# A five-layer graph attention kernel on Trainium2: layer tables kept in processing order, with plain transfers for a tile's own rows

**Profile.** One profiled execution on the slowest core, in us unless ns is written; L12 is line 12 of the kernel. 1 busy time (PEld: TensorE's weight loads), 2 busy tenths in 40 slices (PEclk: granted clock), 3 DMA queues, 4 the chain that ended last, 5 costly groups with the idle time before them and its releaser, 6 DMA issues.

```text
span 4982.6 us, 77265 instructions
## 1 busy us (share of the span) xinstructions
PE 4029.1 (81%) x16447; PEld 2917.9 (59%) x16447; DVE 3032.9 (61%) x7282; ACT 2048.5 (41%) x5310; POOL 2543.4 (51%) x3685
## 2 busy tenths in 40 slices
PE   6999966899993899995577888883899999456676
PEld 3555533455551456663577888882899999222222
DVE  4124517666665776665756566656776666466676
ACT  0101103444441344552455666661334444255666
POOL 4760016744434764444565454544764443466665
PEclk9999988999996999997788999996999999555555
DMA  5323324444223444323555554443554432365644
GB/s 186 104 89 105 122 82 133 149 146 132 94 88 107 147 151 145 108 97 102 167 177 177 173 179 144 146 145 107 166 173 157 133 100 92 121 201 191 201 153 143
DMA packets 191849, 689.06 MB, mean 138 GB/s; under 512 B 57324, under 2 KB 58476, under 8 KB 191584
## 3 DMA queue, kind: packets, MB, share of 16 engines
q0 software_dynamic: 160400, 601.34, 37.4%
q1 hardware_dynamic: 31200, 85.63, 5.0%
HBM read 559.55 MB, written 232.17 MB: 159 GB/s over the span
## 4 chain that ended last, share of the span: by engine, by line
PE 41%; DVE 22%; issue 16%; POOL 9%; DMA 7%; ACT 3%; DVEq 2%; POOLq 1%; ACTq 0%; SPq 0%
PE zps L385 27%; PE zps L381 11%; POOL near L646 6%; DVE acc L1082 3%; DMA near<-z_rows,gidx 3%; DVE stats L1178 3%; DMA node_tab<-stage 3%; PE tps L443 3%; DVE acc L1080 3%; DVE acc L1175 1%; DVE near L1073 1%; ACT h L546 1%; DVE e_s L1039 1%; DVE mean_var L1181 1%; DMA z_rows<-zout,sidx 1%
## 5 line engine op out<-in xcount | busy, mean ns | idle before, releaser
L646 POOL DMA_INDIRECT near<-z_rows,gidx x1000 | 1184.9, 1185 | 458.8 <-issue 257.3
L385 PE MATMUL zps<-whole_odd,whole_turned 128*128 128x396 f32 x3792 | 1290.6, 501 | 67.7 <-DVEq L873 34.4
L385 PEld LDWEIGHTS zps<-whole_odd,whole_turned 128*128 128x128 f32 x3792 | 720.4, 192 | 597.7 <-issue 52.4
L381 PE MATMUL zps<-halves_odd,halves_turned 128*128 128x348 f32 x4266 | 758.8, 341 | 171.2 <-DVE halves_turned L1198 169.3
L381 PEld LDWEIGHTS zps<-halves_odd,halves_turned 128*128 128x128 f32 x4266 | 737.1, 204 | 182.3 <-issue 180.1
L565 ACT ACTIVATE whole_turned<-tps,bias_t 128x128 f32<-128x128 f32 x1580 | 433.9, 378 | 796.1 <-PE tps L443 795.8
L381 PE MATMUL zps<-halves_even,halves_turned 128*128 128x386 f32 x3792 | 706.8, 346 | 34.1 <-DVE halves_turned L1198 34.1
L381 PEld LDWEIGHTS zps<-halves_even,halves_turned 128*128 128x128 f32 x3792 | 683.6, 193 | 38.5 <-issue 38.5
L385 PE MATMUL zps<-whole_even,whole_turned 128*128 128x386 f32 x1896 | 641.9, 496 | 31.9 <-DVE whole_turned L1195 31.9
L486 ACT ACTIVATE zout<-zps 128x792 f32<-128x792 f32 (+2 forms) x395 | 337.0, 853 | 688.5 <-PE zps L385 656.9
L1073 DVE TENSOR_TENSOR near<-near,w_s 128x1536 f32<-128x1536 f32 (+4 forms) x237 | 533.8, 2252 | 112.6 <-DVE w_s L1058 74.3
(11 more groups left out here) (195 smaller groups left out, 4580.4 us busy)
## 6 DMA issues: line engine op xcount, KB each, us to landing
z_rows<-zout SPq DMA_DIRECT2D x79, 396.0 KB, 3.4
whole_turned<-in_x_tiles SPq DMA_DIRECT2D x79, 384.0 KB, 3.2
near<-z_rows,gidx POOLq DMA_INDIRECT x1000
whole_even<-in_L_gnn_W SPq DMA_DIRECT2D x2, 3072.0 KB, 17.6
z_rows<-zout,sidx POOLq DMA_INDIRECT x316, 3.4
whole_odd<-in_L_gnn_W SPq DMA_DIRECT2D x2, 2304.0 KB, 12.4
whole_even<-in_L_gnn_W POOLq DMA_DIRECT2D x1, 3072.0 KB, 13.4
whole_odd<-in_L_gnn_W SPq DMA_DIRECT2D x1, 3072.0 KB, 12.2
```

The source lines that it names most:

```text
L381: mm = pe.matmul(zps[:, T.par, g, 0:L.cols], left, right, start=(c == 0 and k == 0), stop=(c == L.kc - 1 and k == 2))
L385: mm = pe.matmul(zps[:, T.par, g, 0:L.cols], hT[:, T.par, c * P:(c + 1) * P], w_sb[a][:, c, g * L.cols:(g + 1) * L.cols], start=(c == 0), ...
L646: pool.indirect_dma_start(out=target, out_offset=None, in_=table, in_offset=bass.IndirectOffsetOnAxis(ap=index, axis=0), bounds_check=ROWS ...
```

**Starting point.**

| | before |
|---|---|
| median time, us | 4978.98 |
| span of the profiled execution, us | 4982.6 |
| TensorE (PE) busy | 4029.1 us, 81% |
| VectorE (DVE) busy | 3032.9 us, 61% |
| ScalarE (ACT) busy | 2048.5 us, 41% |
| GpSimd (POOL) busy | 2543.4 us, 51% |
| GpSimd gathers of `z` rows into `near` | 1000, 1184.9 us busy, 1185 ns mean |
| GpSimd scatters of `z` | 316, 358.2 us busy, 1134 ns mean |
| plain store of a `z` tile by SyncE (first products), issue to landing | 3.4 us median |

**Task.**

```python
def gat_layer(x, W, attn_l, attn_r, bias, src, dst, heads, dim):
    z = (x @ W).reshape(N, heads, dim)
    el, er = sum(z * attn_l, -1), sum(z * attn_r, -1)
    e = leaky_relu(el[src] + er[dst], 0.2)
    ex = exp(e - segment_max(e, dst)[dst])
    alpha = ex / segment_sum(ex, dst)[dst]
    return segment_sum(alpha[:, :, None] * z[src], dst) + bias   # layers 0 to 2 also add z

x1 = elu(gat_layer(x, W0, ...))        # 12 heads of 64
x2 = elu(gat_layer(x1, W1, ...))       # 12 heads of 64
x3 = gat_layer(x2, W2, ...)            # 1 head of 768
y = layernorm(x + x3)
u = relu(gat_layer(y, V1, ...))        # 8 heads of 128
v = gat_layer(u, V2, ...)              # 1 head of 768
out = layernorm(y + v)
```

**Modification.** The tables of products of layers 1 to 4 and the table `y_rows` are kept in processing order, that is by a node's rank. Own rows and the residual of layer 4 are then 128 consecutive rows, which SyncE loads with plain transfers (`own_rows`), and SyncE also stores `z` and `y` plainly; it now follows the layers tile by tile. GpSimd keeps the gathers of neighbours, the residual of layer 2 and the scatter of the output. Neighbours are found by rank: the setup writes each node's rank to `rank_tab` and gathers from it the ranks of the first three neighbours (`rank_of`) into `ridx_tab`; further neighbours are looked up for every step in layers 1 to 4. The tables of indices are made before the score columns of layers 1 and 2. GpSimd copies the lengths and slots only where there are further steps, and VectorE gives back the row buffer (`rows_used`) ahead of the statistics of layers 2 and 4.

```diff
@@ SyncE
-            for a in SPLIT:
-                sp.wait_ge(mm_done, TILES * (a - 1))
-                load_weights(a)
-            sp.wait_ge(rows_used, TILES * 3)
-            load_bias(4)
+            for a in range(5):
+                L = LAYERS[a]
+                base = a * TILES
+                if a in (1, 2):
+                    sp.wait_ge(mm_done, TILES * (a + 1))
+                    load_weights(a + 2)
+                if a == 3:
+                    sp.wait_ge(rows_used, TILES * 3)
+                    load_bias(4)
+                if a:
+                    for i in range(2):
+                        sp.wait_ge(z_out[i], 16 * USES[i] * a)
+                if a == 4:
+                    for i in range(2):
+                        sp.wait_ge(y_out[i], 16 * USES[i])
+
+                def own_rows(T):
+                    if isinstance(T.t, int) and T.t < 2:
+                        sp.wait_ge(rows_used, base)
+                    else:
+                        sp.wait_ge(rows_used, T.t + base - 1)
+                    sp.dma_start(near[:, T.par, 0, 0:L.width], tile_of(z_dram[a], T)).then_inc(own_in[T.par], 16)
+                    if a == 4:
+                        sp.dma_start(resid[:, T.par, :], tile_of(y_dram, T)).then_inc(y_in[T.par], 16)
+
+                def store_z(T):
+                    sp.wait_ge(z_ready, T.t + base + TILES + 1)
+                    sp.dma_start(tile_of(z_dram[a + 1], T), zout[:, T.par, 0:LAYERS[a + 1].width]).then_inc(z_out[T.par], 16)
+
+                def store_y(T):
+                    sp.wait_ge(normed_ready, T.t + 1)
+                    sp.dma_start(tile_of(y_dram, T), h[:, T.par, 0:D]).then_inc(y_out[T.par], 16)
+
+                lag = 6 if a == 2 else 5
+
+                def step(T):
+                    if a:
+                        own_rows(T)
+                    if a == 2 and not (isinstance(T.t, int) and T.t < 3):
+                        store_y(T.back(3))
+                    if a < 4 and not (isinstance(T.t, int) and T.t < lag):
+                        store_z(T.back(lag))
...
@@ GpSimd, setup
+            pool.wait_ge(rank_ready, 1)
+            pool.dma_start(rank_tab.rearrange("(p c) o -> p (c o)", p=P), rank_no[:]).then_inc(rank_out, 16)
+
+            def rank_of(t, k):
+                pool.indirect_dma_start(
+                    out=ridx_tab[:, t, k:k + 1], out_offset=None, in_=rank_tab,
+                    in_offset=bass.IndirectOffsetOnAxis(ap=idx_tab[:, t, k:k + 1], axis=0),
+                    bounds_check=ROWS - 1, oob_is_err=False).then_inc(ranks_in, 16)
+
+            pool.wait_ge(rank_out, 16)
+            pool.wait_ge(idx_ready, 1)
+            for t in range(TILES):
+                rank_of(t, 1)
             pool.wait_ge(tables_ready, 1)
...
+            several = pool.value_load(sched[0:1, SEVERAL:SEVERAL + 1], min_val=0, max_val=TILES)
+            for first in range(0, TILES, RANKED):
+                block = range(first, min(first + RANKED, TILES))
+                with pool.If(several > first):
+                    for t in block:
+                        rank_of(t, 2)
+                        rank_of(t, 3)
+                    pool.wait_ge(ranks_in, 16 * (TILES + 2 * (first + len(block))))
...
@@ GpSimd, layers
+                table = ridx_tab if a else idx_tab
...
-                    pool.tensor_copy(gidx[:, T.par, :], idx_tab[:, bass.ds(T.t, 1), :].rearrange("p t k -> p (t k)")).then_inc(gcopied, 1)
-                    pool.tensor_copy(glen[:], len_tab[:, bass.ds(T.t, 1), :].rearrange("p t k -> p (t k)")).then_inc(gcopied, 1)
-                    pool.tensor_copy(gslot[:], slots[:, 2:4]).then_inc(gcopied, 1)
-                    pool.wait_ge(gcopied, (T.t + base + 1) * 3)
+                    pool.tensor_copy(gidx[:, T.par, :], table[:, bass.ds(T.t, 1), :].rearrange("p t k -> p (t k)")).then_inc(gcopied, 1)
+                    pool.wait_ge(gcopied, T.t + base + 1)
                     alone(pool)
-                    if norm:
-                        rows_of(x_rows if a == 2 else y_dram, resid[:, T.par, :], gidx[:, T.par, 0:1], resid_in[T.par])
-                    for k in range(2):
+                    if a == 2:
+                        rows_of(x_rows, resid[:, T.par, :], gidx[:, T.par, 0:1], resid_in[T.par])
+                    for k in range(1 if a else 0, 2):
                         rows_of(z_dram[a], near[:, T.par, k, 0:L.width], gidx[:, T.par, k:k + 1], gathered[T.par])
...
+                            rows = gsrc
+                            if a:
+                                pool.memset(gplace[:], FAR).then_inc(place_chain, 1)
+                                ranked = total * (a - 1) + done + j
+                                pool.wait_ge(place_chain, ranked + 1)
+                                alone(pool)
+                                for k in range(2):
+                                    rows_of(rank_tab, gplace[:, k:k + 1], gsrc[:, k:k + 1], place_in)
+                                pool.wait_ge(place_in, ranked * 32 + 32)
+                                alone(pool)
+                                rows = gplace
...
-                def spread_z(T):
-                    pool.wait_ge(z_ready, T.t + base + TILES + 1)
-                    alone(pool)
-                    pool.tensor_copy(sidx[:, T.par, :], idx_tab[:, bass.ds(T.t, 1), 0:1].rearrange("p t k -> p (t k)")).then_inc(scopied, 1)
-                    pool.wait_ge(scopied, T.t + base + 1)
-                    alone(pool)
-                    to_rows(z_dram[a + 1], zout[:, T.par, 0:LAYERS[a + 1].width], sidx[:, T.par, :], z_out[T.par])
...
@@ VectorE, scores and settle
-                    dve.wait_ge(gathered[T.par], (T.use * 2 + (rows_before[T.par] + 2)) * 16)
+                    if a:
+                        alone(dve)
+                        dve.wait_ge(own_in[T.par], (T.use + (USES[T.par] * (a - 1) + 1)) * 16)
+                        alone(dve)
+                        dve.wait_ge(gathered[T.par], (T.use + (rows_before[T.par] + 1)) * 16)
+                    else:
+                        dve.wait_ge(gathered[T.par], (T.use * 2 + 2) * 16)
...
                         link(dve.tensor_tensor(v, v, resid[:, T.par, :], ALU.add))
+                        alone(dve)
+                    dve.sem_inc(rows_used, 1)
                     if norm:
...
                     else:
                         dve.sem_inc(h_ready, 1)
-                    dve.sem_inc(rows_used, 1)
```

More of the change, by code:

```diff
@@ L29 @@
 RING = 4
+RANKED = 8
 START, LEN, SELF, NODE, SRC = 0, 1, 2, 3, 4
@@ L118, in gat_program @@
         place_tab = nc.dram_tensor("place_tab", (ROWS, ROW), I32).ap()
+        rank_tab = nc.dram_tensor("rank_tab", (ROWS, 1), I32).ap()
         odd = max(LAYERS[0].size + LAYERS[1].size, 2 * LAYERS[3].size)
@@ L161, in gat_program @@
         dst_i = more_i[:, 0:3 * EC].rearrange("p (k c) -> p k c", k=3)
-        src_i = sb("src_i", [P, 3, EC], I32)
+        src_i = near[:, 1, 2, 0:3 * EC].bitcast(I32).rearrange("p (k c) -> p k c", k=3)
         edge_i = sb("edge_i", [P, EC], I32)
@@ L173, in gat_program @@
         rank_i = sb("rank_i", [P, 2, TILES], I32)
+        rank_no = sb("rank_no", [P, TILES], I32)
         stage = sb("stage", [P, RING, ROW + 1], I32)
         idx_tab = sb("idx_tab", [P, TILES, 4], I32)
+        ridx_tab = sb("ridx_tab", [P, TILES, 4], I32)
         mask_tab = sb("mask_tab", [P, TILES, 4])
@@ L180, in gat_program @@
         gidx = sb("gidx", [P, 2, 4], I32)
-        sidx = sb("sidx", [P, 2, 1], I32)
         yidx = sb("yidx", [P, 2, 1], I32)
@@ L187, in gat_program @@
         gsrc = sb("gsrc", [P, 2], I32)
+        gplace = sb("gplace", [P, 2], I32)
         glen = sb("glen", [P, 2])
@@ L246, in gat_program @@
         gcopied = sem("gcopied")
-        scopied = sem("scopied")
+        fcopied = sem("fcopied")
+        rank_ready = sem("rank_ready")
+        rank_out = sem("rank_out")
+        idx_ready = sem("idx_ready")
+        ranks_in = sem("ranks_in")
         ycopied = sem("ycopied")
@@ L268, in gat_program @@
         cleared = sem("cleared")
+        y_in = [sem(f"y_in{i}") for i in range(2)]
         resid_in = [sem(f"resid_in{i}") for i in range(2)]
         gathered = [sem(f"gathered{i}") for i in range(2)]
+        own_in = [sem(f"own_in{i}") for i in range(2)]
         rows_used = sem("rows_used")
@@ L281, in gat_program @@
         src_in = sem("src_in")
+        place_chain = sem("place_chain")
+        place_in = sem("place_in")
         acc_ready = sem("acc_ready")
@@ L292, in gat_program @@
         y_out = [sem(f"y_out{i}") for i in range(2)]
+        out_out = [sem(f"out_out{i}") for i in range(2)]
         block = ctx.enter_context(nc.Block())
@@ L358, in _, with tile_of @@
             store_z0(LAST)
-            for a in SPLIT:
-                sp.wait_ge(mm_done, TILES * (a - 1))
-                load_weights(a)
-            sp.wait_ge(rows_used, TILES * 3)
-            load_bias(4)
+            def tile_of(table, T):
```

(66 more changed lines are left out.)

**After the run.** The edit saved 4.4% of the run time.

The changed kernel takes 4762.26 us (median of four runs, 4760.08 to 4763.89), against 4978.57 us for the kernel before (four runs). The ratio is 0.9564, with a 95% interval of 0.955 to 0.9577: 216 us less. The forecast was 4860 us with a range of 4780 to 4930, so the direction was right and the size too small by almost half.

What follows compares the result with a forecast made beforehand. The prediction took TensorE's products to bound the kernel most of the time, except in the last layer, which has none. Its terms, -45 - 40 - 40 - 15 + 20 = -120, gave 4860 us, 8 times in 10 between 4780 and 4930.

Steps and rivals of the forecast that it cites:

- Layer 2 keeps its stalls: Layer 2: VectorE's waits of some 3.7 us each are for no gather and stay, so only -15 us.
- The last layer wins 45 us: Last layer: a shorter GpSimd queue and earlier row buffer release end nearly all 54.1 us of gather waits, about -45 us.
- The boundaries win 40 us: Layer boundaries: plain stores land sooner, -15 us at the two where VectorE splits weights, -5 at two others, -40 in all.
- The blocked scatter and copy: Boundary at 2301 us: scatter (3.29), copy (5.91) and a landing of 7.55 us keep the next layer's gathers waiting 20 us.
- The heads of layers 0, 1 and 3 win 40 us: Layer starts with four rows per node, about 250 us each at 13% TensorE idle: 100 us at most, taken as -40.
- The lookups of ranks cost 20 us: Further steps first look up ranks, exposed where first in their tile: +20 us over four layers.
- The rank tables might delay layer 0: Strongest slower case: rank lookups end after the first products, delaying layer 0 by over 100 us; about 5030 us, slower 0.04.
- VectorE's instruction supply: Part of the slower case of about 5030 us: supplying VectorE with instructions eats the rest of the gain.

**Why the prediction was right in direction and too small.**

**The main cause of the outcome.** More than half of the 216 us is not the work of the moved transfers but a chance effect of where code lies. In the kernel before, VectorE's loop of layer 2, 282 instructions, lay badly in the program, and by the reading of the packets its code was loaded anew on each pass: 153 packets of instructions between 2320 and 3150 us, 3 to 5 in each of twelve stretches as long as a pass, and two stalls of about 3 us in a pass of two tiles, 207 us in all. The change adds instructions ahead of that loop and so happens to move it by 34; after it 11 packets are moved there and the stalls are gone. With 35 instructions that never run put ahead of the loop of the kernel before, and nothing else, that kernel took 4856.95 us instead of 4974.67: 118 us less, with layer 2 down from 1060 to 934 us. With 256 such instructions the kernel before took 4849.88 us, without stalls as well; with 264 it took 4987.64 us, and the changed kernel with 222 took 4992.21 us, both with the stalls. The changed kernel with 128 took 4755.99 us, without them.

The stalls came and went with the place alone. The kernel before has them as it is and with 264 instructions more, and not with 35 or 256; the changed kernel has them with 222, and not as it is or with 128. What makes a place bad was not shown: the count is of the program's instructions, and where the loop lies in memory was not read. That places repeat every 256 instructions was the author's assumption, and the shifts by 256 and by 222 were chosen from it. The runs do not show it: with 222 the changed kernel's loop begins 256 instructions behind its place in the kernel before, and stalls, but the kernel before itself, moved by 256, lost its stalls.

**The rest is the change's own.** Between the kernel before without stalls and the changed kernel lie about 95 us of the medians, 91 us of the profiled spans: 25 in layer 0, 17 in layer 1, 48 in layer 2, nothing in layer 3 and 1 in layer 4. In layer 2 of that stall-free kernel before, VectorE waits 83.2 us of 500 (2500 to 3000) for neighbour gathers and TensorE is busy 450.82; in the same stretch of the changed kernel no such wait is left, TensorE is busy 481.61 us, and GpSimd waits 6.1 us per tile for its buffer (us in total, times, longest):

```profile
POOL gidx L765 <- DVEq L1266: 312.2, 51, 7.5
```

With the release of the row buffer put back behind the statistics the changed kernel took 4760.36 us, so the earlier release has no part in it. The split of 118 and 95 us holds in this order only. Taken the other way, with the stalls present in both, the change costs 17 us (4992.21 against 4974.67 us), and moving the loop away from the bad place then wins 236 (4755.99 us).

**Step by step.**

- *Layer 2 keeps its stalls, waits of about 3.7 us that end for no gather, so only 15 us are won there.* This is the step that failed. It was read rightly that no gather ended them, but they were taken as a property of the layer that the change would leave alone, and no cause was given for them. Layer 2 fell by 174 us: 126 by the end of the code loading and 48 by the rest of the change, whose use the stalls had hidden. The clue was in the profile of the kernel before: the instruction queue moved 243 packets, and 194 of them fell into this one layer.
- *The last layer wins 45 us, nearly all of VectorE's 54.1 us of waits for gathers.* Wrong: 721.4 us before, 721.3 us after. The wait for the gathers did go, but most of what it held stayed as a gap before the same instruction that no wait shown ends. The idle time of VectorE before the first score and before the statistics tells it, for the last 633 us of the kernel before and then of the changed one (busy us, mean ns | idle us before, and what ended it):

```profile
L1178 DVE BATCH_NORM_STATS2 stats<-acc 128x6 f32<-128x384 f32 x150 | 84.0, 560 | 5.2
...
L1039 DVE TENSOR_TENSOR e_s<-near 128x4 f32<-128x4 f32 x74 | 13.9, 187 | 58.9 <-DMA near<-z_rows,gidx 54.1 <-issue 4.8
```
```profile
L1269 DVE BATCH_NORM_STATS2 stats<-acc 128x6 f32<-128x384 f32 x152 | 85.1, 560 | 14.2 <-DVE acc L1171 11.1
...
L1128 DVE TENSOR_TENSOR e_s<-near 128x4 f32<-128x4 f32 x75 | 12.5, 167 | 50.8 <-issue 50.8
```

  Where no gather was late in the kernel before, the gap before the score was 0.40 us (4.8 us over 12 times). So of its 58.9 us over 74 tiles some 30 were this gap and some 29 could be won, an estimate from these rows. In the changed kernel, which waits for own rows and for neighbours one after the other, the gap is 0.68 us (50.8 over 75), so 8 us are left of the win. The release of the row buffer now stands ahead of the statistics, and the gap there grew by 9 us, from 5.2 to 14.2. With the release put back behind them the two gaps were 5.3 and 58.4 us and the layer took 722.9 us. Together the two gaps are 64.1 us before, 65.0 in the changed kernel and 63.7 with the late release: what the shorter queue won here went to the kernel's own gaps. That the second wait lengthens the gap was not tested by itself. The layer also begins earlier than the 633 us suggest, at 4261 us; they hold 75 of its 79 tiles, 8.4 us each and not 8.0.
- *The boundaries win 40 us.* Size wrong, direction right. From the end of a layer's last product copy to the first index copy of the next layer it was 11.0, 10.8, 6.5 and 6.2 us, and is 4.5, 5.2, 4.8 and 4.8 us: 15 us in all. What fell is above all the landing of the last rows, 8.04 us for the scatter and 2.70 us for the plain store at the end of layer 0. The blocked scatter and copy at 2301 and 2305 us (3.29 and 5.91 us) stood beside the last products, whose copy ended at 2312.0; the last scatter began at 2313.5, so they cost next to nothing. That the copy was blocked is read from the times: it takes 0.19 us in the median of its 316, and here ended at 2310.60 us, 0.05 us after VectorE's addition over 6264 columns (6.68 us from 2303.87). That GpSimd and VectorE use a shared path is the author's explanation of this, and no run tested it. The scatter and the copy were added to the chain as if it waited for them, and with the landing of 7.55 us they make 16.75 us and not 20.
- *The heads of layers 0, 1 and 3 win 40 us.* About right for the sum: these layers fell by 25.6, 16.7 and 5.6 us, 48 us together, of which 13 belong to their boundaries and 34 are left, net of the lookups. The 5.6 us of layer 3 are doubtful: in the kernel before with 35, 256 and 264 added instructions that layer took 873.1, 874.7 and 873.1 us, against 872.8 us in the changed kernel. At 1600 to 1700 us, in the head of layer 1, GpSimd's busy time fell from 71.05 to 37.35 us, but TensorE's rose only from 86.75 to 88.20. What limits the heads was not tested; VectorE is busy 77.70 us of the 100.
- *The lookups of ranks cost 20 us.* The size holds as far as the trace shows it: in layer 1's first tile 5.75 us lie between the landing of the edge lookup and the issue of the rows, where it was 1.0 us before, so 4.7 us are added there. If they are added once in each of four layers, that makes 19 us, an estimate. No run took the lookups away. The chain of work in the changed kernel (start, us, what):

```profile
1505.22 3.53 DMA gsrc<-in_src_ext,gedge
...
1511.16 2.29 DMA gplace<-rank_tab,gsrc
...
1514.50 1.17 POOL more L728
```

- *The rank tables might delay layer 0.* This way to a slower kernel did not come: GpSimd still idled 86.4 us before the first index copy, at 707.2 us as before (707.5). VectorE's instruction supply was named there as well, as something that the change might worsen; the change relieved it instead, from 194 packets in layer 2 to 13.

So the forecast missed 98 us. By the lengths of the layers in the two profiled executions, which lie 222 us apart, it missed 102: the loading of code was left out (126), the change's own part in layer 2 was 33 us larger than the 15 given, the heads net of lookups gave 14 us more than the 20 given, and the last layer and the boundaries were put 70 us too high.

**What to carry to other kernels.**

Before crediting a change with what it was made for, look at the instruction queue's packets by stage: here the layer that had 194 of the 243 packets had 207 us of stalls put down to "issue", and instructions ahead of its loop removed them (35 and 256 in the kernel before) or brought them (222 in the changed kernel). Then move the loop with code that never runs and measure both kernels at a good place; here the change is worth about 95 us between good places, while at a bad place of the changed kernel it reads as 17 us slower than the kernel before. Of a wait that a transfer ends, count only what exceeds the engine's own gap before that instruction (here 0.40 us, and 0.68 us in the kernel with a second wait), and add queue entries to a boundary only if they lie behind the last result.

**What the runs showed of the hardware that was not expected.**

- Code that never runs changes the time by up to 5%: the changed kernel takes 4755.99 us with 128 such instructions ahead of one loop and 4992.21 us with 222.
- Eight instructions of difference (256 and 264) move the kernel before from 4849.88 to 4987.64 us.
- The same fault costs more in the better kernel: 126 us of layer 2 in the kernel before and 232 us in the changed one (886.1 to 1118.4). In the kernel before a part is hidden, as VectorE would have waited for gathers anyway (83.2 us of 500 without the stalls, 5.0 with them). The stalls are also longer, 233 us in 36 passes against 207; why the changed kernel with stalls is slower in layer 2 than the kernel before with them (1118.4 and 1059.9 us) was not settled.
- TensorE's granted clock followed: 0.91 in 2700 to 2800 us of the kernel before, where TensorE was busy 82.78 us of the 100, and 1.00 in the changed kernel, with 98.10 us busy. In the same window it was 1.00 in the kernel before with 35 instructions more (92.14 us busy) and 0.88 in the changed kernel with 222 (78.27 us).
